# Second attention layer: a 64-key score block in two halves of the heads, and the denominators behind the last maxima

### Which function is being tuned?

```python
def local_xl_attention(q, kv, Wq, Wkv, Wc, w):
    ...
    qp = (q @ Wq).reshape(b, L, nh, dh) / math.sqrt(dh)
    kvp = kv @ Wkv
    k = kvp[..., :dh][:, :, None, :]
    v = kvp[..., dh:][:, :, None, :]
    cq = qp.reshape(b, C, w, nh, dh)
    ck_e = _extend(k.reshape(b, C, w, 1, dh))
    attn = jnp.einsum('bcxhd,bzyode->bcxhey', cq, ck_e)
    attn = attn.reshape(b, L, nh, 3 * w)
    probs = jax.nn.softmax(attn, axis=-1)
    ...
    ctx = jnp.einsum('bcwhpd,bzdoep->bcwhe', cp, cv_e)
    out = ctx.reshape(b, L, dm) @ Wc
    return out
x = x + _L1_xattn_ref(_layernorm(x, axis=-1), ctx_1024, L1_xattn_Wq, L1_xattn_Wkv, L1_xattn_Wc, 64)
```

### Which lines change?

TensorE (`passes`, `second_pass`, `places`, `shift`): the second pass over the 64-key block was one pass over all 16 heads (i = 2), beside unit 2 of the first pass, and unit 3 of the first pass followed alone. Now it is two passes: heads of row groups 0 and 1 (i = 2) beside unit 2 (row groups 2 and 3), heads of row groups 2 and 3 (i = 3) beside unit 3 (row groups 0 and 1). ScalarE still takes one exponential for both, after i = 3. TensorE (`weighted`): the numerators stay ahead of these passes, the denominators come behind them. VectorE: the normalisation, which stood between the maxima of units 2 and 3, now comes behind the splitting of the maxima. The other two attention layers of this form keep their order of instructions.

```diff
--- before.py
+++ after.py
@@ -249,33 +249,34 @@
     def second_pass(b, i, j):
         p = b // 2
         if j == 0:
-            ge(pe, L.sem("exp_done"), L.at("exp_done", L.exps * b + i))
+            ge(pe, L.sem("exp_done"), L.at("exp_done", L.exps * b + min(i, 2)))
         for e, at, out, k in places(b, i, j):
             pe.matmul(out, k, m.qT[at, p % 2, b % 2, :], start=j == 0, stop=False)
 
     def places(b, i, j):
         p = b // 2
         cols = slice(T * j, T * j + T)
-        for half in range(2) if i == 2 else (None,):
-            for e in range(2):
-                at = group(2 * (i if half is None else half) + e)
-                if not L.shared_kv:
-                    yield e, at, m.pE[:, e, cols], m.keys[at, p % 2, j, b % 2, :]
-                elif half is None:
-                    yield e, at, m.pE[:, e, cols], m.keys1[at, p % 2, j, b % 2, 0:T]
-                else:
-                    yield e, at, m.pE[HALF * half:HALF * half + HALF, e, cols], m.keys1[at, p % 2, j, b % 2, T:KEYS1]
+        for e in range(2):
+            at = group(2 * (i % 2) + e)
+            if not L.shared_kv:
+                yield e, at, m.pE[:, e, cols], m.keys[at, p % 2, j, b % 2, :]
+            elif i < 2:
+                yield e, at, m.pE[:, e, cols], m.keys1[at, p % 2, j, b % 2, 0:T]
+            else:
+                side = slice(HALF * (i - 2), HALF * (i - 1))
+                yield e, at, m.pE[side, e, cols], m.keys1[at, p % 2, j, b % 2, T:KEYS1]
 
     def shift(b, i):
         ge(pe, L.sem("maxT_ready"), L.at("maxT_ready", b + 1))
         for j in range(4):
             for e, at, out, k in places(b, i, j):
                 t = pe.matmul(out, m.spread_b[at, j, 0:k.shape[1]], m.maxT[at, b % 2, :], start=False, stop=j == 3)
-        t.then_inc(L.sem("shifted_ready"), 1)
+        if i != 2:
+            t.then_inc(L.sem("shifted_ready"), 1)
 
     def passes(b2, i2, b1, i1):
 
-        second, first = 0 <= b2 < B and i2 is not None, 0 <= b1 < B
+        second, first = 0 <= b2 < B, 0 <= b1 < B
         if first:
             ge(pe, L.sem("q_ready"), L.at("q_ready", b1 // 2 + 1))
             ge(pe, L.sem("k_ready"), L.at("k_ready", b1 // 2 + 1))
@@ -296,15 +297,16 @@
         pe.transpose(m.bank_ob[:, 512:512 + T], m.max_pieces[:, :, :].rearrange("q h c -> q (h c)"),
                      m.ident_b[:, :]).then_inc(L.sem("maxT_psum"), 1)
 
-    def weighted(b):
-        if L.causal:
-            ge(pe, L.sem("probs_masked"), L.at("probs_masked", 2 * b + 2))
-        else:
-            ge(pe, L.sem("exp_done"), L.at("exp_done", L.exps * (b + 1)))
-        ge(pe, L.sem("v_ready"), L.at("v_ready", b // 2 + 1))
-        ge(pe, L.sem("attended"), L.at("attended", b))
+    def weighted(b, sums=range(2)):
+        if 0 in sums:
+            if L.causal:
+                ge(pe, L.sem("probs_masked"), L.at("probs_masked", 2 * b + 2))
+            else:
+                ge(pe, L.sem("exp_done"), L.at("exp_done", L.exps * (b + 1)))
+            ge(pe, L.sem("v_ready"), L.at("v_ready", b // 2 + 1))
+            ge(pe, L.sem("attended"), L.at("attended", b))
         p, j2 = b // 2, b % 2
-        for ones in range(2):
+        for ones in sums:
             cols = slice(D * ones, D * ones + T)
             for c in range(2 if L.shared_kv else 1):
                 for j in range(4):
@@ -324,7 +326,8 @@
                             v = m.values_blocks[:, p % 2, j2, at:at + BLOCK]
                         t = pe.matmul(V[group(g), cols], v, probs, start=c == 0 and j == 0,
                                       stop=j == 3 and c == (1 if L.shared_kv else 0))
-        t.then_inc(L.sem("weighted"), 1)
+        if 1 in sums:
+            t.then_inc(L.sem("weighted"), 1)
 
     def output(b):
         ge(pe, L.sem("attended"), L.at("attended", b + 1))
@@ -353,10 +356,13 @@
         if L.rope:
             L.of_pair(k + 3, head_scales, "k")
             L.of_pair(k + 4, square_sums, "q")
-        L.of_batch(k - 1, weighted)
         if L.shared_kv:
+            L.of_batch(k - 1, weighted, (0,))
             passes(k, 2, k + 1, 2)
-            passes(k, None, k + 1, 3)
+            passes(k, 3, k + 1, 3)
+            L.of_batch(k - 1, weighted, (1,))
+        else:
+            L.of_batch(k - 1, weighted)
         if L.rope:
             L.of_pair(k + 5, rows)
             L.of_pair(k + 5, square_sums, "k")
@@ -559,14 +565,12 @@
         L.of_batch(k + 1, first_pass, 1)
         if L.shared_kv:
             L.of_batch(k + 1, first_pass, 2)
-            L.of_batch(k - 1, normalise)
             L.of_batch(k + 1, first_pass, 3)
         L.of_batch(k + 1, max_pieces)
         if L.rope:
             L.of_pair(k + 3, scaled, "k")
             L.of_pair(k + 4, variances, "q")
-        if not L.shared_kv:
-            L.of_batch(k - 1, normalise)
+        L.of_batch(k - 1, normalise)
         if L.rope:
             L.of_pair(k + 5, variances, "k")
         L.of_pair(k + 2, values)
```

### What did one profiled run look like?

One profiled execution on the slowest core, in us unless ns is written; L12 is line 12 of the kernel. 1 busy time (PEld: TensorE's weight loads), 2 busy tenths in 40 slices (PEclk: granted clock), 3 DMA queues, 4 the chain that ended last, 5 costly groups with the idle time before them and its releaser, 6 DMA issues.

```text
span 1464.2 us, 30273 instructions
## 1 busy us (share of the span) xinstructions
PE 880.0 (60%) x10926; PEld 630.3 (43%) x10953; DVE 848.8 (58%) x2701; ACT 361.1 (25%) x829; POOL 558.7 (38%) x594
## 2 busy tenths in 40 slices
PE   1866766506841498989982225888734677754213
PEld 0545555403421376767761113676611566621001
DVE  1566666423432355555336884788588448857665
ACT  1322222102310122222211221444232343332000
POOL 1226677777027755450004435877011013310000
PEclk9987778657655577777776555899855555577655
DMA  7601000001832666650000000000000000000000
GB/s 231 206 2 44 30 15 5 1 1 49 235 92 49 44 33 34 33 31 2 2 2 1 0 0 1 2 3 3 2 0 0 0 1 0 0 0 1 0 0 29
DMA packets 42234, 43.41 MB, mean 30 GB/s; under 512 B 11923, under 2 KB 32163, under 8 KB 42108
## 3 DMA queue, kind: packets, MB, share of 16 engines
q0 software_dynamic: 10240, 11.60, 9.3%
q1 hardware_dynamic: 31868, 30.10, 7.1%
HBM read 32.18 MB, written 18.87 MB: 35 GB/s over the span
## 4 chain that ended last, share of the span: by engine, by line
PE 32%; DVE 24%; issue 15%; DVEq 10%; POOL 8%; DMA 4%; ACT 3%; POOLq 2%; SPq 1%; PEldq 0%; ACTq 0%; PEld 0%
PE pO L325 6%; PE pX L254 6%; POOL slot_rows L1512 4%; DVE mx L518 3%; PE pS L239 3%; DMA slot_results<-region 3%; PE pS L1205 2%; POOL region L1707 2%; DVEq L537 2%; DVE region L1238 2%; DVE region L1236 1%; DVEq L524 1%; DVE amax L722 1%; PE pO L926 1%; DVEq L756 1%
## 5 line engine op out<-in xcount | busy, mean ns | idle before, releaser
L518 DVE TENSOR_REDUCE mx<-pS 128x8 f32<-128x1024 f32 (+1 forms) x128 | 139.2, 1088 | 181.4 <-PE pS L239 116.4
L596 POOL TENSOR_TENSOR rstd<-var,minus_half 128x1 f32<-128x1 f32 (+1 forms) x128 | 76.8, 602 | 389.7 <-DVE var L592 198.4
L1707 POOL DMA_INDIRECT region<-slot_results,slots x128 | 129.1, 1008 | 149.3 <-issue 100.1
L1512 POOL DMA_INDIRECT slot_rows<-region,slots x128 | 125.8, 983 | 38.9 <-issue 38.9
L419 ACT ACTIVATE probs<-pX 128x1024 f32<-128x1024 f32 x96 | 98.4, 1025 | 150.5 <-PE pX L273 150.2
L254 PE MATMUL pX<-qT,keys 32*128 32x128 f32 x1024 | 93.7, 334 | 6.9 <-ACT probs L419 3.6
L244 PE MATMUL pS<-keys,qT 32*128 32x128 f32 x1024 | 95.5, 338 | 0.0
L254 PEld LDWEIGHTS pX<-qT,keys 32*128 32x128 f32 x1024 | 79.3, 231 | 28.0 <-issue 24.9
L239 PE MATMUL pS<-region,qT 32*128 32x192 f32 x512 | 80.2, 431 | 7.6 <-DVE mx L518 7.2
L254 PE MATMUL pX<-qT,region 32*64 32x128 f32 (+1 forms) x1024 | 81.5, 337 | 3.4 <-ACT probs L419 3.3
L244 PEld LDWEIGHTS pS<-keys,qT 32*128 32x128 f32 x1024 | 80.9, 235 | 2.5 <-issue 2.5
(11 more groups left out here) (376 smaller groups left out, 2290.3 us busy)
## 6 DMA issues: line engine op xcount, KB each, us to landing
region<-experts_dram SPq DMA_DIRECT2D x32, 320.0 KB, 3.9
slot_rows<-zeros SPq DMA_DIRECT2D x1, 3072.0 KB, 11.3
region<-slot_rows SPq DMA_DIRECT2D x32, 96.0 KB, 3.1
process_w<-processT_dram SPq DMA_DIRECT2D x1, 2048.0 KB
slot_rows<-region,slots POOLq DMA_INDIRECT x128, 2.1
slot_results<-region SPq DMA_DIRECT2D x32, 64.0 KB, 3.0
region<-slot_results,slots POOLq DMA_INDIRECT x128
out_dram<-x SPq DMA_DIRECT2D x1, 1024.0 KB, 5.1
```

Of the source, the lines that this page charges most:

```text
L518: dve.tensor_reduce(out, src, AX.X, ALU.max).then_inc(L.sem("maxed"), 1)
L596: pool.tensor_tensor(m.rstd[:, b, :], m.var[:, b, :], m.minus_half[:, 0:1], ALU.pow).then_inc(ready, 1)
L1512: pool.indirect_dma_start(out=m.slot_rows, out_offset=bass.IndirectOffsetOnAxis(ap=m.slots[:, j, k:k + 1], axis=0), in_=m.xw[:, j, :], in_ ...
L1707: pool.indirect_dma_start(out=m.gathered[:, j, k, :], out_offset=None, in_=m.slot_results, in_offset=bass.IndirectOffsetOnAxis(ap=m.slots[ ...
```

### How fast was the old version?

| | |
|---|---|
| median of 3 runs | 1468.52 us (1465.27 to 1469.59) |
| the profiled execution's own time | 1465.9 us |
| its span | 1464.2 us |
| mean granted TensorE clock | 0.682 |
| TensorE matmul busy | 880.0 us (60%) |
| VectorE busy | 848.8 us (58%) |
| ScalarE busy | 361.1 us (25%) |
| GpSimd busy | 558.7 us (38%) |

### What happened to the run time?

New time over old: 1.0172, so slower.

| | before | changed |
|---|---|---|
| median | 1467.19 us (1463.71 to 1472.6, 6 runs) | 1495.7 us (1479.1 to 1500.06, 6 runs) |
| ratio | | 1.0172, 95% interval 1.0131 to 1.0212 |
| the profiled execution's own time | 1465.9 us | 1486.1 us |
| its span | 1464.2 us | 1484.4 us |
| mean granted TensorE clock | 0.682 | 0.689 |

A forecast was written before the change was run, and what follows sets the result against it. The prediction held the kernel bound by a TensorE-VectorE loop once per batch: 4.2 us in place of 6.2, 2.0 us over 16 batches making 31 us, less 7 us for the clock, so 24 us and 1444.5 us; range 1434 to 1456 us.

The forecast's parts named there:

- the two passes at 3.3 us together: TensorE's halved 64-key block: both passes take 3.3 us, including a new wait of about 0.5 us.
- that model pass: Pass over the first two groups of heads, alternating products on different row groups: 1.35 us, taken as pattern for the halves.
- The block in halves was forecast to gain: 64-key block: by the forecast's account, halves alone make the kernel about 10 us faster than before, 1457 us.
- Moving the denominators behind the passes: TensorE, each batch: the denominators, 2.02 us, moved behind the passes cover the fourth maximum and the splitting.
- the forecast had 0.9 us: TensorE, each batch: the query projection and gaps take 0.9 us, beside 3.3 us for both passes.
- all 2.0 us lie on the path of all 16 batches: Halved block, 4.2 us in place of 6.2: the whole saving counts in 16 batches, making 31 us.
- The forecast looked at the output product alone: VectorE's later normalisation starts some 1.4 us before the output product needs it, so should stay off the path.
- take back 7 us: TensorE clock: with fewer pauses it may spend more time low; an estimated 7 us of the gain given back.
- The rival named in the forecast: TensorE without pauses stays low, adding some 3 us per batch, 48 us against 31 gained: 1486 us; slower given 0.03.

The follow-up runs named there:

- both corrections: Changed kernel with the halved passes' products not alternating and VectorE's sum of gathered expert rows and layer norm ahead of the normalisation; 1444.22 us, ratio to before 0.9830.

### Why was the prediction wrong?

The forecast was 24 us faster; the kernel became 28 us slower. The main cause: the 64-key block in two halves, its products alternating with those of the first pass, takes 5.13 us per batch where the whole block took 3.87 us and the forecast had 3.3 us. The second-pass matmuls have 64-column weights, the first-pass matmuls 128-column weights, and the two kinds do not overlap on TensorE; halving the block doubled the number of stretches and made none of them shorter. Putting the same matmuls one kind after the other, and nothing else, took the changed kernel from 1495.7 to 1444.85 us, and making the block whole again took it to 1448.08 us. At the higher clock the longer passes (1.26 us) only use up what the covered wait gives (1.75 or 0.97 us); what came on top is a lower clock inside these passes and, in nine steps, a new wait for VectorE.

1. **The forecast sized the two passes at 3.3 us together, wait included, by a pass in which both kinds have 32x128 weights. They took 5.13 us. This term failed.** In that model pass the kinds ran through each other, 1.35 us in all. With 32x64 weights on one side there is a pause in the weight loads of 0.17 to 0.23 us at each change, and a stretch of four second-pass matmuls takes 0.43 us where one of eight had taken 0.45. Grouped by kind, the two passes take 3.88 us: 1.25 of the 1.83 us by which the term was short come back, and the other 0.58 us stay, since even then the kinds run one after the other. The trace of before had it in plain view: the whole 64-key block, beside its unit, already ran as 0.45, 0.59, 0.45, 0.59 us one after the other, with starts 0.38 to 0.52 us apart and next to no overlap. The Trainium skill, "TensorEngine Tiling (Array Packing)", section Key Properties, states that "Mode switching requires drain" when the tiling mode changes, and not just the tile; the pauses of 0.17 to 0.23 us between 32x64 and 32x128 weights agree with it.

2. **The block in halves was forecast to gain; by itself it loses.** With only the halves put into the kernel before, the time was 1493.9 us against 1469.7, ratio 1.016. With the halves taken out of the changed kernel it was 1448.08 us. With the halves kept and the products grouped it was 1444.85 us; the intervals of these two overlap, so no gain of the halves is shown even then.

3. **Moving the denominators behind the passes, to cover the last maximum and the splitting of the maxima, worked.** The 2.29 us between the passes and the transposition of the maxima, 1.59 us of them a wait (0.7 to 1.3 us in the steps with value projections), became 0.54 us in one kind of step and 1.32 us in the other (the forecast had 0.9 us), a gain of 1.75 and 0.97 us. Fifteen steps at the mean of 1.36 us are 20 us, and the kernel with this part alone (whole block, late denominators and normalisation) is 22 us faster than before. That the two numbers agree is luck: in that kernel's trace the nine steps in which VectorE has extra work gained 2.3 us (153.4 to 151.1) and the steps behind them 21.8 us (92.5 to 70.7), of which covered waits are about 8 us by the same mean. The mean clock rose from 0.78 to 0.99 in the latter, and the rest of their gain goes with it.

4. **That all 2.0 us lie on the path of all 16 batches was wrong for nine steps.** The forecast looked at the output product alone, for which the late normalisation is indeed early enough. But in nine steps VectorE also sums gathered expert rows (1.92 us, about 3 us with its statistics), and this work now stands with the normalisation between the denominators and the next first maximum. TensorE waits about 1.9 us there, in each of the nine, and its waits for VectorE over them sum to 19.1 us where they were 16.2 us before. With products grouped the nine steps took 151.5 us against 153.4 before, the steps without a sum 71.6 us against 92.5: nearly all of the gain is in the latter. Putting the sum ahead of the normalisation moved the wait (2.98 us before the output product) and did not remove it: 1444.22 us against 1444.85. In the changed kernel with its long passes the same move measured 1482.93 against 1495.7 us, which is not clear of the noise. These waits took away the gain of nine steps; they do not turn the change into a loss by themselves, since the kernel with the whole block has them too (20.6 us) and is 22 us faster than before.

5. **The clock was expected to take back 7 us because TensorE pauses less. The sign was wrong.** In the steps without a sum the mean granted clock rose from 0.78 to 0.89 with the change and to 0.98 with the products grouped, where TensorE pauses least. In the kernel before, the low stretches of these steps began just after or beside a wait of 0.7 to 2.2 us. In the changed kernel some also began inside the alternating passes, where TensorE had not waited over 0.2 us; that the short pauses there bring the clock down was not tested apart. With the halves alone put into the kernel before, the clock did go down in the nine steps, from 0.80 to 0.73. The rival named in the forecast, a TensorE held at the lower level because it no longer pauses, is refuted for the traced executions by the same numbers.

6. **Where the low clock falls matters, and makes the alternation dearer than its own time.** Between the changed kernel and the one with grouped products, the fifteen steps differ by 31.8 us (254.9 and 223.1). Of these, 17.4 us are the longer passes (14 times 1.24 us), and 12 us is the time that numerators, passes and denominators took beyond their length at the higher clock (25 us against 13 us). Where the clock fell inside them the two passes took up to 6.7 us, and denominators at the lower level took 3.73 us in place of 2.02.

The two executions traced for the changed kernel, 1486.1 and 1478.7 us, are among its shorter ones (1478.7 to 1500.7 us over ten runs). What the longer ones do was not seen, so some 10 to 15 us of the 51 us between the medians are not placed. The five executions over 1498 us had a mean granted clock of 0.676 to 0.680 over the whole run, the two traced ones 0.689 and 0.686; in which layer the clock was lower is not known. The third attention layer, not touched by the change, took 168 to 177 us in the traces of all kernels, at mean clocks that differ as well; a part may lie there.

### What carries over to other kernels?

Before taking the time of a reshaped matmul group from a neighbour, compare the weight shapes of everything that will be interleaved: matmuls with the same row groups but 64 and 128 columns of weights ran one kind after the other here, and each stretch had a cost that halving it did not halve. Keep matmuls of one tile shape together (shown here in one arrangement), and cover a wait of TensorE with long uniform work such as the denominators. When an operation is moved behind a later wait on an in-order engine, list what stands behind it in every kind of step, the steps with extra work too.

### What was not expected of the hardware?

- Four matmuls with 32x64 weights in a stretch of their own took 0.43 us, eight took 0.45 us. With 32x128 weights on both sides, the 16 second-pass matmuls, 8 first-pass matmuls and 8 of the shift took 1.31 to 1.35 us together; a halved pass with the same counts took about 2.5 us ((5.13 - 0.19) / 2).
- In the steps without a sum, the kernel with grouped products held a granted clock of 0.98 over 71.6 us, while the kernel before, with a wait of 0.9 to 2.2 us in most of them, had 0.78 over 92.5 us.
- Sixteen second-pass matmuls with 32x64 weights on four row groups took 0.67 us, on two row groups 1.09 us.
- The changed kernel's ten runs span 22 us, eight of the kernel before 10.5 us. That alternating shapes make the time less steady is not shown: four runs with the halves alone, which alternate too, span 9 us, and four with both corrections 14 us.
